# Output product and next projection in one token pipeline, scores as columns, second-layer weights folded in the first stage

### Which function is being tuned?

```python
def _L0_gnn_ref(x, adj, W_seq, a1, a2, W_out, b_out):   # 2048 tokens, 512 wide, 16 heads
    seq = (x @ W_seq).reshape(N, H, DH)
    score1 = jnp.einsum('nhd,d->hn', seq, a1)
    score2 = jnp.einsum('nhd,d->hn', seq, a2)
    scores = jax.nn.leaky_relu(score1[:, :, None] + score2[:, None, :], negative_slope=ALPHA)
    attn = jax.nn.softmax(scores + (1.0 - adj)[None, :, :] * MASK_VAL, axis=-1)
    hidden = jnp.einsum('hij,jhd->ihd', attn, seq).reshape(N, D_IN)
    return jax.nn.elu(hidden @ W_out + b_out)
...
    Wh = jnp.einsum('nf,hfd->hnd', x, W)                # layer 1: 8 heads
    e_src = jnp.einsum('hnd,hd->hn', Wh, a1)
    e_dst = jnp.einsum('hnd,hd->hn', Wh, a2)
...
h = jnp.maximum(_layernorm(x, axis=-1), 0.0)
x = x + _L0_gnn_ref(h, adj, ...)
h = jnp.maximum(_layernorm(x, axis=-1), 0.0)
x = x + _L1_gnn_ref(h, adj, ...)
...
```

### What does the change do?

`finish0` and `project` become one block, `middle`: in round n the output half works on token tile n and the projection half on tile n - 6. Scores of both layers come out as columns, with the turned tile as the stationary side of the matmul, and source scores are turned to rows tile by tile. In `prepare` scores, score rows and the marks of empty rows go through one group per tile, three tiles of `hT` are kept, VectorE makes both folding products of layer 0, GpSimd those of layer 1, which VectorE folds at tiles 6 and 10. `factors` reads the score columns, no longer stores `arow` and, in layer 1, takes over the product for the mean of V.

```diff
 # prepare: VectorE
-            dve.tensor_tensor(prod[0], w[:], av[:, 0, :]..., ALU.mult).then_inc(folded, 1)
...
+            for j in range(2):
+                dve.tensor_tensor(prod[j], w[:], av[:, j, :]..., ALU.mult).then_inc(folded, 1)
+                dve.wait_ge(folded, 2 * j + 1)
+                fold(dve, k, 0, j, prod[j]).then_inc(folded, 1)
             dve.wait_ge(consts, 3)
             rowless(0)
...
+            def group(t):
+                dve.wait_ge(g_done, t + 1)
+                if 1 <= t <= NT:
+                    last = dve.tensor_copy(k.sc[:, t - 1, 0:2 * H], psR[:, 0, 0:2 * H])
+                if t >= 2:
+                    last = dve.tensor_copy(k.arow[0:H, P * (t - 2):P * (t - 1)], psR[0:H, 2, :])
+                if t < NT:
+                    last = dve.tensor_scalar(k.E[:, P * t:P * (t + 1)], psR[:, 1, :], EDGE, None, ALU.mult)
+                last.then_inc(g_taken, 1)
 # prepare: TensorE (rows and empties go; per tile: turn(t + 1), value(t), group(t), adjacency)
+            def group(t):
+                if t:
+                    pe.wait_ge(g_taken, t)
+                if 1 <= t <= NT:
+                    if t == 1:
+                        pe.wait_ge(folded, 4)
+                    for f in range(KT):
+                        last = pe.matmul(psR[:, 0, 0:2 * H], hT[(t - 1) % 3][:, f, :], k.wab[:, 0, f, 0:2 * H], ...)
+                if t >= 2:
+                    last = pe.transpose(psR[0:H, 2, :], k.sc[:, t - 2, 0:H], k.ident[:])
+                if t < NT:
+                    pe.wait_ge(marked, t + 1)
+                    last = pe.matmul(psR[:, 1, :], k.ones[:], mark[t % 2][:], start=True, stop=True)
+                last.then_inc(g_done, 1)
...
+            for t in range(NT, NT + 2):
+                group(t)
 # prepare: SyncE, at the end
+            sp.wait_ge(g_taken, NT + 2)
+            sp.dma_start(k.a_dram[0:H, :], k.arow[0:H, :]).then_inc(a_out, 16)
+            sp.wait_ge(a_out, 16)
 # factors
-            sp.dma_start(k.a_dram[0:H, :], k.arow[0:H, :]).then_inc(s_o, 16)
-            sp.wait_ge(s_o, 16)
...
-            dve.tensor_reduce(mx[:], k.brow[0:H, :], AXX, ALU.max).then_inc(s_mx, 1)
+            dve.tensor_reduce(mp[:], B.rearrange("p t h -> p h t"), AXX, ALU.max).then_inc(s_mx, 1)
...
-            for t in range(NT):
-                pe.transpose(psB[:, t, :], k.brow[0:H, t * P:(t + 1) * P], k.ident[0:H, 0:H])
-            for t in range(NT):
-                last = pe.transpose(psA[:, t, :], k.arow[0:H, t * P:(t + 1) * P], k.ident[0:H, 0:H])
+            pe.transpose(psX[:], mp[:], k.ident[:]).then_inc(s_t, 1)
...
+            if i == 1:
+                for f in range(KT):
+                    last = pe.matmul(psV[:], k.hb[:, f, :], k.w1[:, f, :], ...)
 # middle: SyncE loads w_out, bias, X, w2 (w1 and its vectors are there already)
 # middle: TensorE
+            turn_o(0)
+            for n in range(LAST):                       # LAST = NT + AHEAD, AHEAD = 6
+                t = n - AHEAD
+                if n < NT:
+                    if n + 1 < NT:
+                        turn_o(n + 1)
+                    product(n)                          # waits oT_made n + 1, z_made n - 1
+                if n in (1, 3):
+                    pe.wait_ge(wsum if n == 1 else wsq, 1)
+                    pe.matmul(psS[:, 1, n // 2:n // 2 + 1], k.ones[:], st[:, n - 1:n], ...).then_inc(wtot, 1)
+                if 0 <= t + 1 < NT:
+                    turn_h(t + 1)                       # waits h_made t + 2, hT_made t + 1
+                if t >= 0:
+                    value(t)                            # waits hT_made t + 1, v_taken t - 1
+                    scores(t)                           # waits s_taken t; hT stationary, 16 columns
+                if t >= 1:
+                    score_row(t - 1)                    # waits s_taken t; turns k.sc to rows
+            score_row(NT - 1)
 # middle: ScalarE
+            turned_o(0)
+            for n in range(LAST):
+                t = n - AHEAD
+                if t >= 1:
+                    values(t - 1)
+                if n + 1 < NT:
+                    turned_o(n + 1)
+                if n % CH == 0 and 0 < n <= NT:
+                    root(n // CH - 1)
+                if 0 <= t + 1 < NT:
+                    turned_h(t + 1)
...
+                if n < NT:
+                    expo(n)
+                if 0 <= t + 2 < NT:
+                    normed(t + 2)
 # middle: VectorE
+            for n in range(LAST):
+                t = n - AHEAD
+                if n % CH == 0 and 0 < n <= NT:
+                    norm(n // CH - 1)
+                if t >= 1:
+                    scored(t - 1)
+                if t >= 2 and (t - 2) % CH == CH - 1:
+                    score_rows((t - 2) // CH)
+                if n < NT:
+                    exponent(n)
+                if 0 <= t < NT:
+                    token_sum(t)
+                if n < NT:
+                    residual(n)
+                if n in weight:                         # {0: sum of w2, 2: centred, 4: variance, 8, 9, 10: scale, clip, round}
+                    weight[n]()
```

More of the change, by code:

```diff
@@ L235, in _ @@
                     transposed(t, s)
-                if t == 0:
-                    rows(t)
+                if t in (6, 10):
+                    j = (t - 6) // 4
+                    dve.wait_ge(w1_multiplied, j + 1)
+                    fold(dve, k, 1, j, w1_prod).then_inc(w1_folded, 1)
                 c, s = divmod(t, CH)
@@ L264, in h_transposed @@
                 act.wait_ge(h_turned, t + 1)
[L265 to L268, removed]
+                if t >= 3:
+                    act.wait_ge(g_done, t - 1)
+                act.activation(hT[t % 3][:], psT[:], ACT.Copy).then_inc(hT_made, 1)
             def straight(t):
@@ L306, in value @@
                 for f in range(KT):
-                    last = pe.matmul(psV[t % 2][:], hT[t % 2][:, f, :], w[:, f, :], start=(f == 0), stop=(f == KT - 1))
+                    last = pe.matmul(psV[t % 2][:], hT[t % 3][:, f, :], w[:, f, :], start=(f == 0), stop=(f == KT - 1))
                 last.then_inc(v_done, 1)
-            def rows(t):
-                pe.wait_ge(e_taken, max(t, 1))
+            def group(t):
                 if t:
[L313 to L323, removed]
+                    pe.wait_ge(g_taken, t)
[3 more added lines that the diff above has]
+                    for f in range(KT):
+                        last = pe.matmul(psR[:, 0, 0:2 * H], hT[(t - 1) % 3][:, f, :], k.wab[:, 0, f, 0:2 * H], start=(f == 0), stop=(f == KT - 1))
+                if t >= 2:
[4 more added lines that the diff above has]
+                last.then_inc(g_done, 1)
             def adjacency(t, s):
@@ L338, in _ @@
                     turn(t + 1)
-                if t:
-                    rows(t)
                 value(t)
-                empties(t)
+                group(t)
                 for s in range(2):
                     adjacency(t, s)
-                if t == 0:
-                    pe.wait_ge(folded, 3)
-                    rows(t)
+            for t in range(NT, NT + 2):
+                group(t)
 CHUNK_LN = 7
@@ L375, in fold @@
     for f in range(KT):
-        last = dve.tensor_reduce(k.wab[:, i, f, 32 * j:32 * j + H], prod[:, f, :].rearrange("p (h d) -> p h d", h=H), AXX, ALU.add)
+        last = dve.tensor_reduce(k.wab[:, i, f, H * j:H * j + H], prod[:, f, :].rearrange("p (h d) -> p h d", h=H), AXX, ALU.add)
     return last
@@ L401 @@
 LN_STEPS = 6
[L404 to L473, removed]
-            dve.tensor_tensor(hs[:, 0:2, :], hs[:, 0:2, :], hs[:, 2:4, :], ALU.add).then_inc(s_ms, 1)
-            dve.wait_ge(s_ms, NC + 1)
-            dve.tensor_tensor(hs[:, 0, :], hs[:, 0, :], hs[:, 1, :], ALU.add).then_inc(s_ms, 1)
-            dve.wait_ge(s_ms, NC + 2)
-            for f in range(KT):
-                dve.tensor_scalar(hb[:, f, :], k.ones[:], hs[:, 0, f:f + 1], 1.0 / N, ALU.mult, ALU.mult).then_inc(s_ms, 1)
-            dve.wait_ge(m_ready, 1)
-            dve.tensor_copy(k.meanV[:], psV[0][:])
-        @block.tensor
-        def _(pe):
-            def turn(c, s):
-                t = 4 * c + s
-                pe.wait_ge(h_ready, t + 1)
-                hT_taken.free(pe, t)
-                for f in range(KT):
-                    last = pe.transpose(psT[s % 2][:, f, :], h[s % 2][:, f * P:(f + 1) * P], k.ident[:])
-                last.then_inc(t_done, 1)
-            def values(c, s, b):
-                t = 4 * c + s
-                hT_taken.over(pe, t)
-                v_taken.free(pe, t)
-                for f in range(KT):
-                    last = pe.matmul(psV[s % 2][:], hT[b][:, f, s * P:(s + 1) * P], w[:, f, :], start=(f == 0), stop=(f == KT - 1))
-                last.then_inc(v_ready, 1)
-            for c in range(NC):
-                b = c % 2
-                turn(c, 0)
-                for s in range(CH):
-                    if s + 1 < CH:
```

(192 more changed lines are left out.)

185 lines of the change are left out of this document (90 added, 95 removed).

### What does the profiler show before the change?

One profiled execution on the slowest core, in us unless ns is written; L12 is line 12 of the kernel. 1 busy time (PEld: TensorE's weight loads), 2 busy tenths in 40 slices (PEclk: granted clock), 3 DMA queues, 4 the chain that ended last, 5 costly groups with the idle time before them and its releaser, 6 DMA issues. The chain is left out here.

```text
span 1454.2 us, 42369 instructions
## 1 busy us (share of the span) xinstructions
PE 1299.3 (89%) x19376; PEld 957.1 (66%) x19376; DVE 1007.0 (69%) x1299; ACT 782.5 (54%) x634; POOL 144.9 (10%) x146
## 2 busy tenths in 40 slices
PE   5896999999999978769869999997797689999999
PEld 3554999999999953334369999997343334444444
DVE  6656999999999939943299887885797856221111
ACT  3554999999999703322159988880331724100000
POOL 1000000000000015100000000000683311100010
PEclk9998899999999989889979999998799899999999
DMA  9552010101011042100010100101600000000001
GB/s 347 181 181 91 31 60 33 60 32 61 32 61 52 12 177 77 58 29 1 1 61 33 61 33 33 33 4 42 236 0 1 1 0 1 0 0 0 37 36 43
DMA packets 26294, 81.15 MB, mean 56 GB/s; under 512 B 2680, under 2 KB 3576, under 8 KB 20984
## 3 DMA queue, kind: packets, MB, share of 16 engines
q1 hardware_dynamic: 26128, 78.59, 15.1%
HBM read 65.80 MB, written 12.78 MB: 54 GB/s over the span
## 5 line engine op out<-in xcount | busy, mean ns | idle before, releaser
L658 ACT ACTIVATE neg<-abc,bc 128x2048 int8<-128x2048 f32 x282 | 536.5, 1988 | 2.3 <-DMA abc<-a_dram 1.5
L798 PE MATMUL att_ps<-pair,AT 128*128 128x66 f16 x4096 | 370.6, 192 | 13.2 <-DVE neg L715 12.9
L798 PEld LDWEIGHTS att_ps<-pair,AT 128*128 128x128 fp8e4 x4096 | 366.6, 98 | 16.1 <-issue 10.5
L800 PE MATMUL att_ps<-pair,neg 128*128 128x132 f16 x4096 | 371.0, 221 | 0.0
L800 PEld LDWEIGHTS att_ps<-pair,neg 128*128 128x128 fp8e4 x4096 | 368.0, 96 | 0.0
L794 PE MATMUL att_ps<-pair,pos 128*128 128x66 f16 x4096 | 263.8, 193 | 14.6 <-DVE pos L718 12.8
L794 PEld LDWEIGHTS att_ps<-pair,pos 128*128 128x128 fp8e3 (+1 forms) x4096 | 262.0, 97 | 15.0 <-issue 13.0
L794 PE MATMUL att_ps<-pair,neg 128*128 128x66 f16 x4096 | 263.7, 194 | 0.0
L794 PEld LDWEIGHTS att_ps<-pair,neg 128*128 128x128 fp8e3 (+1 forms) x4096 | 261.9, 99 | 0.0
L715 DVE TENSOR_TENSOR neg<-neg,AT 128x2048 int32<-128x2048 int32 (+1 forms) x104 | 220.5, 2121 | 0.3
L705 DVE TENSOR_SCALAR neg<-abc,bc 128x2048 uint8<-128x2048 f32 x102 | 129.3, 1280 | 0.0
(11 more groups left out here) (218 smaller groups left out, 1524.2 us busy)
## 6 DMA issues: line engine op xcount, KB each, us to landing
abc<-a_dram SPq DMA_DIRECT2D x24, 1024.0 KB, 4.8
X<-in_x SPq DMA_DIRECT2D x8, 1024.0 KB, 13.7
abc<-in_adj SPq DMA_DIRECT2D x8, 1024.0 KB, 8.3
stage<-in_adj SPq DMA_DIRECT2D x8, 1024.0 KB, 5.3
a_dram<-a SPq DMA_DIRECT2D x16, 256.0 KB, 5.5
x_dram<-X SPq DMA_DIRECT2D x4, 1024.0 KB, 4.3
S<-a_dram SPq DMA_DIRECT2D x4, 1024.0 KB, 9.1
X<-x_dram SPq DMA_DIRECT2D x1, 4096.0 KB, 16.9
```

The lines of the kernel that those rows point to most:

```text
L658: last = act.activation(neg[:, c, :].bitcast(I8), abc[h % 2][:], ACT.Sign, bias=k.bc[:, 0, c, h:h + 1])
L798: pe.matmul(ps[:, bank, o:o + 2 * W], k.AT8[:, c, cols].bitcast(FP8), pair[b][:, c, 0].rearrange("p l w -> p (l w)"), start=first, stop=la ...
L800: last = pe.matmul(ps[:, bank, o:o + 4 * W], neg[:, c, cols].bitcast(FP8), pair[b][:, c, 1:3].rearrange("p s l w -> p (s l w)"), start=Fal ...
```

### How fast was the old version?

| what | us |
|---|---|
| median of 3 runs | 1456.71 (1456.15 to 1457.68) |
| the profiled execution's own time | 1456.03 |
| its span | 1454.2 |
| PE busy / DVE busy / ACT busy | 1299.3 / 1007.0 / 782.5 |
| PE busy of the 15 us from 590 us / from 650 us | 11.76 / 13.83 |
| DVE busy of the 15 us from 590 us / from 650 us | 12.60 / 3.34 |

### What did the forecast say?

The prediction took TensorE and the order in which its waits are met as the bound. It summed 16 us won between the attentions, 10 lost in the first stage and 5 won in the factor stages to 11 us won: 1446 us, 1433 to 1462.

### Faster or slower?

The kernel now needs 2.4% less time.

The changed kernel took 1421.6 us, median of four runs (1418.65 to 1423.19), against 1457.2 us for the kernel before: a ratio of 0.9756, with a 95% interval of 0.974 to 0.9771, that is 35.6 us less. The forecast was 1446 us, 1433 to 1462.

What follows compares the result with a forecast made beforehand.

Steps and rivals of the forecast that it cites:

- Rounds that carry both halves are bound by TensorE, with VectorE hidden: Ten joint rounds of the fused stage: TensorE sets about 9.6 us each; VectorE's serial work, within 6.2 us per token, stays hidden.
- the feared 11.5 us a round: Joint rounds, strongest way to slower: TensorE meets ScalarE and VectorE late, 11.5 us not 9.6, near 1464 us; slower 0.20.
- Scores with the turned tile stationary, 1.65 us a tile and 0.2 us for the row turn: Scores in both stages: eight loads and short products per token at 0.206 us a record, 1.65 us, row turn about 0.2.
- 11 us had been booked: First stage: scores going from 1.14 to 1.65 us a token, with the row turn, cost about 11 us over 16 tokens.
- instead of 9.6 us: Joint rounds: two times 3.88 us, scores and a score-row turn make about 9.6 us a round, 96 us for ten.
- instead of 5.7 us: Closing rounds of the projection alone: six rounds of 5.7 us add 34 us.
- Six output rounds of 6.2 us each: Start of the fused stage: the first six tokens have only output work, 6.2 us each, to about 571 us.
- Closing copies, store and switch of 9 us: End of the fused stage: last copies, store and stage switch take an estimated 9 us, from 701 to 710 us.
- The first stage loses 10 us: First stage: scores, VectorE's second folding product and a later end, against waits of the old order, net 10 us lost.
- The second folding product on VectorE was priced at 6.65 us: First stage: VectorE making both folding products adds 6.65 us before the first mark.
- The last two groups and the store, about 4 us by the forecast: End of the first stage: the last two groups and the store come behind, about 4 us.
- The two factor stages win 5 us: Both factor stages lose a long reduction and 32 small turns each, about 5 us won together by estimate.

### Why the forecast had the direction and a third of the size

The forecast was 11 us won, 35.6 us were measured. The main cause of the measured outcome is the stage between the two attentions: 192.1 us before, 156.9 us after. TensorE waits there 12.0 us instead of 33.6 us, and its busy time falls from 158.5 to 145.0 us: 5.4 us of that only moved, since the product for the mean of V is now made in `factors`, and the same output products took 669 ns each at a mean granted clock of 0.91 and 629 ns at 0.96. About half of the 35.1 us is the overlap: with the projection set 16 tiles behind, so that nothing is joint, and all else kept, the kernel took 1439.8 us, 16 to 18 us more, and the stage 17.0 us more. The other half is there without any overlap, and was not taken apart to the end. Errors of both signs stand in the forecast's sum: the output rounds, the factor stages and the moved foldings cost more than was booked, the scores, the closing and VectorE's product less, and the second kind was the larger.

*Rounds that carry both halves are bound by TensorE, with VectorE hidden.* Right. In the ten joint rounds TensorE was busy 84.16 of 84.16 us at the full granted clock, and the rounds that carried a norm or a step of the w2 scaling, clipping and rounding took the same 8.66 us; the feared 11.5 us a round did not come. But the forecast's picture of why that pays was not the whole. With nothing joint, a plain output round (3.9 us, one without a norm or w2 step) and a round of the projection alone (4.79 us) together cost what a joint round does (8.66 us). The overlap wins only where TensorE had waited. With nothing joint but the w2 scaling, clipping and rounding moved to rounds of the projection, in which VectorE has little to do, the kernel took 1428.8 us, and the stage won 7.1 of its 17.0 us back. The other 9.9 us were not tested; by the trace they are 6.9 us of waits of TensorE, in the output rounds with a norm (6.2 us instead of 3.9 us) and around the switch between the halves, and 3.0 us of its busy time.

*Scores with the turned tile stationary, 1.65 us a tile and 0.2 us for the row turn.* This is the step that failed first, and it failed in both stages. The price was 0.206 us for each of eight records, read from products for the marks that stand alone, two records a tile. With the layer 1 scores made twice, each further set of eight cost 0.89 us, and the kernel took 1438.2 us, 15.6 us more for 16 tiles. In the first stage the new products keep TensorE busy 15.6 us and the row turns 4.4 us, in all 20.0 us against 18.2 us for the old rows: 1.8 us more where 11 us had been booked. Joint rounds came out at 8.66 us instead of 9.6 us and closing rounds at 4.79 us instead of 5.7 us, some 15 us over the sixteen rounds. Here the Trainium skill states, under "TensorE: Matmul & The Clock Gate", section "Step-by-step: what each phase is for", that TensorE pulls a weight load ahead of running matmuls when the row groups do not conflict or the load goes to the background weight buffer; the trace agrees that loads are hidden, with 128 loads of 192 ns each that keep busy only 16.8 us, and sets of eight loads and products that cost 0.89 us, less than eight such loads in a row.

*Six output rounds of 6.2 us each.* Too low: the first joint round's copy came 42.6 us after the first turned copy, not 36.8 us. TensorE, which takes its work in order, waits 8.4 us there for the sum and the squares of w2, made by VectorE and ScalarE, with nothing of the projection to fill the wait. *Closing copies, store and switch of 9 us.* Too high: from the last copy of V to the table load it is 4.0 us, where the old projection needed 12.6 us for its last score rows and the mean. The parts of the stage side by side: 36.8 us forecast and 42.6 us measured for the output rounds, 96 and 84.2 us for the joint ones, 43 and 30.2 us behind them, in all 175.8 and 156.9 us.

*The first stage loses 10 us.* Wrong in sign: with its factors it came out 3.9 us shorter. Besides the scores two terms were mis-sized. The second folding product on VectorE was priced at 6.65 us, as its first one had taken; but that one ran beside GpSimd's. With one product put back on GpSimd it took 6.64 us again, alone 2.29 us, so both products together now take less than the one did. The Trainium skill says under "GPSIMD Engine Reference", section Specifications, that the two engines share their SBUF interfaces and that VectorE's operations with two SBUF inputs contend there; this agrees with 6.64 against 2.29 us. And the term that was left out pointed the other way: the layer 1 load and foldings in the first stage. Left out of the changed kernel, they save 6.4 us (1412.8 us). The last two groups and the store, about 4 us by the forecast, were right: from the last copy of V to the table load it is 8.2 us (123.62 to 131.78) and was 3.8 us (130.35 to 134.16).

*The two factor stages win 5 us.* They won next to nothing: from table load to first mask layer 0 takes 5.98 us instead of 7.50 us, but layer 1 takes 8.33 us instead of 7.01 us. The forecast had no price for the product for the mean of V, 5.3 us of TensorE's time, which this stage took over in layer 1.

*Is the moved folding the gain?* No. Put alone into the old kernel, it took 6.9 us from the stage between the layers and added 8.7 us to the first stage: 1456.9 us, no change.

Open: of the 18 us of the stage that are not overlap, 6.9 us go with the foldings and 8.7 us with the shorter end of the projection by the traces (5.4 us of that is the mean's product, which only moved); that end, one block instead of two, the scores as columns and the regrouped first stage were not undone one by one, so these shares are argued and not shown. The first stage's table load ranged from 126.9 to 133.4 us among kernels whose first stage is the same, so its share of 3.9 us is good to a few microseconds. The stages behind layer 1's first mask took 3.0 us more, and 1.6 to 4.2 us more in the five other kernels with the fused stage; the reason stays open.

### What carries over to other kernels?

Joining two stages on TensorE paid here for the waits that it filled, and nothing per round where each stage alone already kept TensorE busy: so count TensorE's idle time and clock in both windows first, and look whether the side work that causes the waits could simply move to where its engine is idle. Price a run of short products by what a further set of them costs, or by busy time over count of a back-to-back run, not by isolated records or the mean of one. Work moved out of a stage must be priced where it lands, and a duration read beside another engine's is not that operation's own.

### What did the runs show of the hardware?

GpSimd's product of 128 by 2048 fp32 elements took 4.52 us beside VectorE's, and 4.52 us in the changed kernel, where VectorE waited nearly all of that time (36.17 to 41.73 us); VectorE's same product went from 2.29 to 6.64 us. So here the whole slowing fell on VectorE, and 6.64 us is near the sum of the two, 6.81 us. GpSimd's timeline, kernel after:

```profile
35.88 4.52 POOL L191 TENSOR_TENSOR w_prod<-w,av 128x2048 f32<-128x2048 f32 x1 [34.01 <-DMA av<-in_a]
```

The output stage of the kernel before shows a contention with smaller tiles too, in the timelines of VectorE and GpSimd, but there both engines are slowed:

```profile
545.61 0.68 DVE L977 SCALAR_TENSOR_TENSOR z<-z,e 128x512 f32<-128x512 f32 x1
...
549.52 1.75 DVE L977 SCALAR_TENSOR_TENSOR z<-z,e 128x512 f32<-128x512 f32 x1
```

```profile
548.27 1.05 POOL L866 TENSOR_TENSOR o<-V,den 128x512 f32<-128x512 f32 x1 [11.96 <-DMA av<-in_a]
549.27 1.45 POOL L877 TENSOR_TENSOR prod<-w,av 128x512 f32<-128x512 f32 x1
550.68 1.49 POOL L866 TENSOR_TENSOR o<-V,den 128x512 f32<-128x512 f32 x1
```

The same step of VectorE on 128 by 512 elements, L977, takes 0.68 us while GpSimd waits and 1.75 us beside its products; GpSimd's step L866 takes 1.05 us at 548.27 and 1.49 us beside VectorE's steps at 550.68. How the two engines take turns was not tested.
